# One transformer layer on one core: the last batch's tail cut by token tile, new written orders, and no matmuls on zeros in TensorE's gaps

## The chip, the cores and the metric

One core of a Trainium2 chip runs the whole program. Its engines (TensorE, VectorE, ScalarE, GpSimd, and SyncE for transfers) each run their own list of instructions in the written order and meet only through semaphores. The metric is device time in microseconds (us), lower is better.

## The reference

The input is 8 batches of 256 tokens by 256 channels. Attention has 16 heads of 16 channels, causal, with rotary mixing of q and k; the feed-forward part is one linear layer with ternary weights.

```python
x = x + attn(_layernorm(x), w_qkv, b_qkv, w_o, b_o)
x = x + ffn(_layernorm(x), weight, bias)
# attn: qkv = x @ w_qkv + b_qkv; q, k rotated; logits = q k^T / 4, causal; softmax; @ v; @ w_o + b_o
# ffn:  scale = mean|weight|; w_t = clip(round(weight / scale), -1, 1); x @ (w_t * scale)^T + bias
```

## The kernel before

Tokens lie in two tiles (T = 2) of 128 rows. A batch passes through these steps, each a small function that is called once for each batch in the list of its engine.

- The first normalisation: `first_statistics` (VectorE), `deviation` (GpSimd: variance plus epsilon to the power -0.5, and the shift), `first_normalise` (ScalarE), `xn_transpose` (TensorE). `xn_high` and `xn_low` split the result into a high and a low part, so that three matmuls of reduced precision make one product.
- `qk_project` (two halves of 12 matmuls) and `v_project` (12). `rope_products` (VectorE), `rope_sum` and `low_parts` (GpSimd or VectorE) and `high_parts` (ScalarE) rotate q and k and split them. SyncE's `move_high` and `move_low`, six transfers a batch, lay them out as `qk_rows`.
- `scores` (six a batch) writes logits to PSUM banks, and `maxima` reads them for the row maxima. Batch 0 has four banks for this, the others two. `split_maxima`, `maxima_transpose` and `max_t_copy` turn the maxima, and `move_maxima` brings them as two more rows into `qk_rows`.
- `scores_t` computes the logits again, transposed and with the maximum already subtracted. `exps` (ScalarE), `causal` (GpSimd) and `values` (TensorE, four groups, output in `pv_ps`) follow.
- The tail of a batch: `o_copy`, `o_transpose`, `normalise_attention`, `attn_transpose`, `attn_t_copy`, `attn_project`, `residual`, `second_statistics`, `deviation2`, `second_normalise`, `xn2_transpose`, `xn2_t_copy`, `xn2_low`, `ternary_linear`, `output`, `store`. Projection, second transpose and ternary linear all use the one bank `c_ps`; so `attn_project` of one batch waits until `output` of the batch before has read it.

The order is written out by hand for each engine, with batches interleaved: while batch b is in `scores_t`, batch b+1 is in `scores` and batch b+2 in the projections. SyncE issues its transfers in written order too, and waits for the source of each before it looks at the next.

TensorE also has matmuls on a tile of zeros whose result is never read: `busy_start` (8 and 4), `keep_busy` (5, 1, 5, 2, 5) around the first three batches' normalisation, and `busy_end` (4, 2, 12, 2) in the last tail.

Of the kernel before, what the change touches and what calls it, by code (L numbers as in the profile page):

```python
# [34 lines left out]
F32 = mybir.dt.float32  # L35
# [6 lines left out]
P = 128  # L42
# [45 lines left out]
def layer_kernel(nc, x, w_qkv, qk_b, v_b, w_o, b_o, w_f, b_f, consts, const_rows, out):  # L88
    ctx = ExitStack()
    with ctx:  # L90
# [156 lines left out]

        GROUP_FILLS = (4, 6, 10, FILLS)
# [27 lines left out]
        def _(sp):  # L276
# [36 lines left out]

            load_x(0)
# [18 lines left out]
            move_high(0, 1)  # L333
            move_low(0, 1)
            move_low(0, 0)
# [8 lines left out]
            move_low(2, 1)  # L344
            move_high(3, 0)
            move_low(3, 0)
            move_high(3, 1)
            move_maxima(1)
            move_low(3, 1)
            move_high(4, 0)  # L350
            move_high(4, 1)
            move_maxima(2)
            move_low(4, 1)
            move_low(4, 0)
# [5 lines left out]
            move_low(5, 1)  # L360
            store(1)
            move_high(6, 0)
            move_maxima(4)
            move_high(6, 1)
            move_low(6, 1)
            move_low(6, 0)
            move_maxima(5)
            move_high(7, 0)
            store(2)
            move_high(7, 1)  # L370
            move_low(7, 0)
            move_low(7, 1)
            move_maxima(6)
            store(3)
# [4 lines left out]
            store(7)  # L379
            sp.wait_ge(y_out, 16 * B)  # L380

        @block.gpsimd
        def _(pool):
# [43 lines left out]

            def add_bias2(d):
# [16 lines left out]
            low_value_weights()  # L445
            for i in range(SLOTS):
                nc.gpsimd.memset(v[i][:, :, :, HD:VW], 1.0).then_inc(v_ones, 1)
            nc.gpsimd.memset(ones[:], 1.0).then_inc(memsets, 1)
            deviation(1)
            add_bias(0)  # L450
            rope_sum(0, pool, 0)
            ternary_weights()
            deviation(2)
            rope_sum(1, pool, 0)
            rope_sum(1, pool, 1)
            deviation(3)
            low_parts(1, pool, 0)
            rope_sum(2, pool, 0)
            rope_sum(2, pool, 1)
            low_parts(2, pool, 0)  # L460
            deviation(4)
            causal(0, 0)
            rope_sum(3, pool, 0)
# [3 lines left out]
            low_parts(3, pool, 0)  # L467
# [3 lines left out]
            deviation(5)  # L471
# [6 lines left out]
            rope_sum(4, pool, 1)  # L478
            causal(1, 4)
            add_bias(1)  # L480
            causal(1, 5)
            deviation2(0)
            low_parts(4, pool, 0)
            add_bias2(0)
            causal(2, 0)
            deviation(7)
            causal(2, 1)
            causal(2, 2)
            causal(2, 3)
            causal(2, 4)  # L490
            rope_sum(5, pool, 0)
            causal(2, 5)
            low_parts(5, pool, 0)
            add_bias(2)
            rope_sum(5, pool, 1)
# [8 lines left out]
            rope_sum(6, pool, 0)  # L504
            add_bias(3)
            rope_sum(6, pool, 1)
            deviation2(2)
            low_parts(6, pool, 0)
            add_bias2(2)
            causal(4, 0)  # L510
            causal(4, 1)
            causal(4, 2)
            rope_sum(7, pool, 1)
            causal(4, 3)
            rope_sum(7, pool, 0)
            causal(4, 4)
            low_parts(7, pool, 0)
            causal(4, 5)
            add_bias(4)
            causal(5, 0)  # L520
            deviation2(3)
            causal(5, 1)
            add_bias2(3)
            causal(5, 2)
            causal(5, 3)
            causal(5, 4)
            add_bias(5)
            causal(5, 5)
            deviation2(4)
            causal(6, 0)  # L530
            add_bias2(4)
# [6 lines left out]
            deviation2(5)  # L538
            causal(7, 0)
            causal(7, 1)  # L540
            add_bias2(5)
# [7 lines left out]
            add_bias2(7)  # L549
            deviation2(7)  # L550

        @block.scalar
        def _(act):
# [75 lines left out]

            high_weights(0)  # L630
# [12 lines left out]
            xn_high(2)  # L643
            high_parts(1, 0)
            high_parts(1, 1)
            first_normalise(3)
            v_copy(2)
            max_t_copy(0)
            xn_high(3)
# [3 lines left out]
            first_normalise(4)  # L653
            exps(0, 1)
            exps(0, 2)
            exps(0, 3)
            high_parts(3, 0)
            exps(0, 4)
# [900 lines left out]
```

## Time and profile before

| what | value |
|---|---|
| time, median of 3 runs | 217.67 us (216.44 to 219.4) |
| the profiled execution | 217.96 us; span 216.2 us; mean granted clock 0.929 |
| PE (TensorE matmul) busy | 180.4 us, 83% of the span |
| DVE (VectorE) busy | 149.9 us, 69% |
| POOL (GpSimd) busy | 125.0 us, 58% |
| ACT (ScalarE) busy | 108.7 us, 50% |
| chain of waits by engine | PE 41%, DVE 19%, ACT 11%, POOL 9%, DMA 9%, issue 7% |

PE is TensorE's matmul row, PEld its weight loads, SPq a transfer's issue on SyncE. The clock is a share of full speed: 1.00 is 2.4 GHz, 0.50 is 1.2 GHz. A row's bracket gives how long the engine had been idle and what ended it. Durations of matmuls overlap, so that starts are the better measure of their pace.

### The profile page before, as it was taken

The numbers are of one execution on the slowest core, as the hardware profiler recorded it, in microseconds if no ns is written. First come the engines' busy times: TensorE is split into PE (matmuls) and PEld (weight loads), VectorE is DVE, ScalarE is ACT, GpSimd is POOL, SyncE is SP. The second block draws the span as 40 slices with busy tenths as digits, with TensorE's granted clock in tenths as the row PEclk, the third lists the DMA queues.
The fourth block names the chain that finished last, engine by engine and source line by source line (L and its number), as shares of the span: only waits on it lengthen the run. The fifth ranks groups of instructions, "written<-read, shape, count | busy, mean of one in ns | idle before, by whom it ended". The sixth has DMA issues, their size and how long they took to land.

```text
span 216.2 us, 4858 instructions
## 1 busy us (share of the span) xinstructions
PE 180.4 (83%) x1868; PEld 140.4 (65%) x1868; DVE 149.9 (69%) x329; ACT 108.7 (50%) x205; POOL 125.0 (58%) x212
## 2 busy tenths in 40 slices
PE   6299689589784998899988999899969989887843
PEld 1267559369554886688857976777857766655513
DVE  1839877997886689869966996879957663533411
ACT  3442234134664348484678236666754877924030
POOL 1924974064794149974597269459935847953130
PEclk9769999856999599999999999999999999999985
DMA  6999796709549000741066114704901001010101
GB/s 221 337 321 203 171 181 144 149 9 207 86 105 193 7 0 0 183 120 50 6 162 132 52 19 126 157 9 128 212 8 58 0 2 55 3 49 0 49 0 52
DMA packets 20423, 21.42 MB, mean 99 GB/s; under 512 B 1584, under 2 KB 19120, under 8 KB 20400
## 3 DMA queue, kind: packets, MB, share of 16 engines
q1 hardware_dynamic: 20112, 20.32, 39.6%
q10 hardware_dynamic: 288, 0.79, 1.0%
q8 instruction: 15, 0.25, 0.5%
q14 instruction: 8, 0.07, 0.1%
HBM read 4.59 MB, written 2.10 MB: 31 GB/s over the span
## 4 chain that ended last, share of the span: by engine, by line
PE 41%; DVE 19%; ACT 11%; POOL 9%; DMA 9%; issue 7%; SPq 2%; POOLq 0%; ACTq 0%; DVEq 0%
PE a_ps L1133 8%; DVE neg_max L851 7%; PE scoret_ps L1198 6%; ACT probs L588 5%; PE pv_ps L1222 4%; DMA qk_rows<-max_t 4%; PE c_ps L1241 4%; PE c_ps L1267 3%; PE score_ps L1172 3%; DMA qk_rows<-parts 3%; POOL roped L265 3%; DVE rope_s L832 3%; DVE rope_c L831 2%; PE score_ps L1166 2%; DMA xs<-in_x 2%
## 5 line engine op out<-in xcount | busy, mean ns | idle before, releaser
L851 DVE TENSOR_REDUCE neg_max<-score_ps 128x2 f32<-128x512 f32 (+1 forms) x90 | 57.6, 682 | 13.8 <-PE score_ps L1172 13.6
L588 ACT ACTIVATE probs<-scoret_ps 128x512 f32<-128x512 f32 x90 | 49.0, 599 | 33.2 <-PE scoret_ps L1198 31.9
L402 POOL TENSOR_SCALAR_AFFINE_SELECT probs<-probs 128x256 f32<-128x256 f32 (+1 forms) x96 | 45.1, 491 | 31.3 <-ACT probs L588 30.2
L265 POOL TENSOR_TENSOR roped<-rope_c,rope_s 128x512 f32<-128x512 f32 x15 | 19.5, 1306 | 20.0 <-DVE rope_s L832 20.0
L1198 PE MATMUL scoret_ps<-qk_rows 64*128 64x256 f32 (+1 forms) x240 | 24.7, 306 | 6.4 <-DMA qk_rows<-max_t 3.4
L1222 PE MATMUL pv_ps<-probs,v 128*32 128x128 f32 (+1 forms) x512 | 24.5, 329 | 1.5 <-ACT o_t L628 0.8
L1172 PE MATMUL score_ps<-qk_rows 62*128 62x128 f32 (+1 forms) x240 | 25.6, 314 | 0.0
L1198 PEld LDWEIGHTS scoret_ps<-qk_rows 64*128 64x128 f32 x240 | 17.8, 195 | 12.0 <-ACT probs L588 5.1
L1133 PE MATMUL a_ps<-xn_h,wqk_h 128*128 128x256 f32 x64 | 20.9, 326 | 0.8 <-DVE xn_l L880 0.8
L831 DVE SCALAR_TENSOR_TENSOR rope_c<-a_ps,qk_bias,const 128x256 f32<-128x256 f32 x32 | 15.2, 476 | 8.2 <-PE a_ps L1133 8.1
L1222 PEld LDWEIGHTS pv_ps<-probs,v 128*32 128x32 f32 x512 | 14.6, 109 | 9.3 <-issue 1.5
L1133 PE MATMUL a_ps<-xn_h,wqk_l 128*128 128x256 f32 x64 | 19.1, 298 | 0.0
L1133 PE MATMUL a_ps<-xn_l,wqk_h 128*128 128x256 f32 x64 | 19.0, 297 | 0.0
L1172 PEld LDWEIGHTS score_ps<-qk_rows 62*128 62x128 f32 x240 | 18.3, 202 | 0.3
L1166 PE MATMUL score_ps<-tri_bf,ident_bf 64*128 64x128 bf16 (+1 forms) x90 | 15.1, 249 | 3.7 <-DVE neg_max L851 1.9
L1241 PE MATMUL c_ps<-wo,attn_t 128*128 128x256 f32 x64 | 15.7, 389 | 1.6 <-DVE xs L901 1.4
L425 POOL TENSOR_TENSOR x_bias<-xs,linear_bias 128x512 f32<-128x512 f32 x8 | 10.3, 1282 | 10.9 <-DVE x L889 5.5
L1133 PEld LDWEIGHTS a_ps<-xn_h,wqk_h 128*128 128x128 f32 x64 | 13.4, 210 | 3.0 <-issue 2.3
L832 DVE SCALAR_TENSOR_TENSOR rope_s<-a_ps,qk_bias,const 128x256 f32<-128x256 f32 x32 | 15.2, 474 | 0.0
L598 ACT ACTIVATE xn<-x,shift,rstd 128x256 f32<-128x256 f32 x16 | 8.8, 600 | 12.4 <-POOL shift L393 12.2
L432 POOL TENSOR_TENSOR x_bias<-x,linear_bias 128x512 f32<-128x512 f32 x8 | 10.2, 1277 | 8.3 <-DVE x L889 8.3
L1166 PE MATMUL score_ps<-tri_bf,swap_bf 64*128 64x128 bf16 (+1 forms) x90 | 14.9, 249 | 0.0
(104 smaller groups left out, 381.4 us busy)
## 6 DMA issues: line engine op xcount, KB each, us to landing
qk_rows<-parts SPq DMA_DIRECT2D x48, 256.0 KB, 4.2
xs<-in_x SPq DMA_DIRECT2D x8, 256.0 KB, 6.3
out_y<-xs SPq DMA_DIRECT2D x8, 256.0 KB, 2.5
qk_rows<-spare_r SPq DMA_DIRECT2D x6, 256.0 KB, 8.5
wqkv<-in_w_qkv ACTq DMA_DIRECT2D x2, 384.0 KB, 4.0
spare<-in_rows SPq DMA_DIRECT2D x1, 512.0 KB, 6.0
const<-in_consts SPq DMA_DIRECT2D x1, 256.0 KB, 5.4
wo<-in_w_o SPq DMA_DIRECT2D x1, 256.0 KB, 6.3
```

Of the source, the lines that this page charges most:

```text
L265: eng.tensor_tensor(roped[:, s], rope_c[:, s], rope_s[:, s], ALU.add if s else ALU.subtract).then_inc(rope_made[s], 1)
L402: nc.gpsimd.affine_select(out=blk, in_=blk, compare_op=ALU.is_ge, fill=0.0, base=0, pattern=[[0, blk.shape[1]], [1, P]], channel_multiplie ...
L588: nc.scalar.activation(probs[n // 6][:, n % 6, :], exp_banks(b, m)[n % 2][:], ACT.Exp, scale=HD ** -0.5).then_inc(exp_done, 1)
L831: nc.vector.scalar_tensor_tensor(rope_c[:, s, w], src, bias, cos, ALU.add, ALU.mult)
L832: last = nc.vector.scalar_tensor_tensor(rope_s[:, 1 - s, w], src, bias, sin, ALU.add, ALU.mult)
L851: nc.vector.tensor_reduce(neg_max[a % 2][:, t, r, pairs.start:pairs.stop], max_banks(a, m)[r][:].rearrange("p (h k) -> p h k", k=keys), AX ...
L1133: last = mm(dst, wpart[:, c, cols], xpart[:, c, :], start=c == 0 and xpart is xn_h and wpart is wqk_h, stop=c == C - 1 and xpart is xn_l)
L1166: mm(diagonal, (ident_bf if i == r else swap_bf)[rows, :], tri_bf[rows, 0:len(pairs), :], start=i == 0, stop=False, skip_group_check=True)
L1172: last = mm(dst[:, i * keys:(i + 1) * keys], rows[:, 0, t * P:(t + 1) * P], rows[:, 1, 0:keys], start=False, stop=u == pairs[-1], skip_gro ...
L1198: last = mm(dst[:, i * width:(i + 1) * width], rows[:, 1, t * P:(t + 1) * P], rows[:, 0, t * P:S], start=True, stop=True)
L1222: last = mm(pv_ps[VW * i:VW * (i + 1), base + t * P:base + S], v[c % SLOTS][:, t, 4 * g + i, :], src, start=t == 0, stop=t == 1)
L1241: last = mm(c_ps[:, cols], src_t[:, c, t * P:(t + 1) * P], w[:, c, :], start=c == 0, stop=c == C - 1)
```

## The change

First, the last batch's steps behind `values` work on one token tile at a time, in functions named `..._tile(t)`, with PSUM banks of their own for each tile (`TAIL_BANKS`); the result is stored in two transfers. Second, the written order of all five engines is changed from the first batch on. Third, `keep_busy` and the calls of `busy_end` are gone; `busy_start` stays. No other matmul is removed or added.

```diff
+        LAST = B - 1
+        TAIL_BANKS = dict(attn=(a1_ps, scoret_ps[0]), project=(score_ps[1], scoret_ps[1]), xn2=(a0_ps, pv_ps), ffn=(a1_ps, scoret_ps[0]))
...
+            def store_tile(t):
+                wait(sp, y_made, LAST + 2 + t)
+                sp.dma_start(out[LAST, t * P:(t + 1) * P], xs[:, LAST, t]).then_inc(y_out, 16)
...
+            def add_bias_tile(t):
+
+                wait(pool, x2_made, LAST + t + 1)
+                wait(pool, y_made, LAST + 1)
+                nc.gpsimd.tensor_tensor(x2_bias[:, t], x2[:, t], linear_bias[:, 1], ALU.add).then_inc(x2_bias_made, 1)
+
+            def deviation_tile(t):
+
+                wait(pool, var2_made, LAST + t + 1)
+                wait(pool, xn2_made, LAST)
+                nc.gpsimd.tensor_scalar(rstd2[:, 0, t:t + 1], mean_var2[:, t, 1:2], 1.0, EPS, ALU.mult,
+                                        ALU.add).then_inc(rstd2_step, 1)
...
-            add_bias2(7)
-            deviation2(7)
+            add_bias_tile(0)
+            deviation_tile(0)
+            deviation_tile(1)
+            add_bias_tile(1)
...
             o_copy(7, 0)
-            o_copy(7, 1)
             second_normalise(6)
+            o_copy_tile(0)
+            o_copy_tile(1)
             xn2_t_copy(6)
-            attn_t_copy(7)
-            second_normalise(7)
-            xn2_t_copy(7)
+            attn_t_copy_tile(0)
+            attn_t_copy_tile(1)
+            second_normalise_tile(0)
+            second_normalise_tile(1)
+            xn2_t_copy_tile(0)
+            xn2_t_copy_tile(1)
...
+            xn2_low(6)
             normalise_attention(7, 0)
             normalise_attention(7, 1)
-            xn2_low(6)
             output(6)
-            residual(7)
-            second_statistics(7)
-            xn2_low(7)
-            output(7)
+            residual_tile(0)
+            statistics_tile(0)
+            residual_tile(1)
+            statistics_tile(1)
+            xn2_low_tile(0)
+            xn2_low_tile(1)
+            output_tile(0)
+            output_tile(1)
...
+            def attn_project_tile(t):
+                wait(pe, attnt_made, LAST + t + 1)
+                wait(pe, y_made, LAST + 1)
+                for c in range(C):
+                    last = mm(TAIL_BANKS["project"][t][:, 0:D], attn_t[:, c, t * P:(t + 1) * P], wo[:, c, :], start=c == 0,
+                              stop=c == C - 1)
+                last.then_inc(proj_ps, 1)
...
             busy_start(4)
-            keep_busy(5)
             qk_project(0, 0)
...
-            ternary_transpose()
             v_project(1, rope_mul, 3)
-            keep_busy(2)
             xn_transpose(2, rope_mul, 4)
-            keep_busy(5)
+            ternary_transpose()
             qk_project(2, 0, v_made, 2)
```

Three places of the new order. **VectorE at the start**: between the split of the q and k weights (`wqk_l`) and the first rotary products (`rope_c`), before:

```order
L786 TENSOR_TENSOR wqk_l<-wqkv,wqk_h 128x512
L839 COPY v_bias_cols<-v_bias 128x256
L775 BN_STATS stats<-xs 128x6 x2
L778 BN_AGGR mean_var<-stats 128x2 x2
L880 TENSOR_TENSOR xn_l<-a_ps,xn_h 128x512
L831 SCALAR_TENSOR_TENSOR rope_c<-a_ps,qk_bias,const 128x256
```

and now:

```order
L842 TENSOR_TENSOR wqk_l<-wqkv,wqk_h 128x512
L831 BN_STATS stats<-xs 128x6 x2
L834 BN_AGGR mean_var<-stats 128x2 x2
L936 TENSOR_TENSOR xn_l<-a_ps,xn_h 128x512
L895 COPY v_bias_cols<-v_bias 128x256
L831 BN_STATS stats<-xs 128x6 x2
L834 BN_AGGR mean_var<-stats 128x2 x2
L887 SCALAR_TENSOR_TENSOR rope_c<-a_ps,qk_bias,const 128x256
```

The copy of the value bias (`v_bias_cols`) stands behind `xn_low(0)` instead of in front of it, and batch 2's statistics come earlier.

**SyncE's queue from batch 0's maxima to batch 2's** (`parts` are the q and k rows, `max_t` the maxima), before:

```order
L304 DMA qk_rows<-max_t 2x8x256 x2
L286 DMA qk_rows<-parts 16x16x256 x10
L304 DMA qk_rows<-max_t 2x8x256 x2
L286 DMA qk_rows<-parts 16x16x256 x4
L304 DMA qk_rows<-max_t 2x8x256 x2
```

and now:

```order
L308 DMA qk_rows<-max_t 2x8x256 x2
L290 DMA qk_rows<-parts 16x16x256 x6
L308 DMA qk_rows<-max_t 2x8x256 x2
L290 DMA qk_rows<-parts 16x16x256 x6
L308 DMA qk_rows<-max_t 2x8x256 x2
```

Batch 1's maxima used to follow four of batch 3's row transfers; now none of batch 3's stands in front of them.

**TensorE behind the last `values`**, before (the first rows turn batch 7's attention output, `c_ps<-const,xn` is batch 6's second transpose, `L1267` its ternary linear):

```order
L1232 MATMUL a_ps<-const,o_t 128x128 x4
L1232 MATMUL pv_ps<-const,o_t 128x128 x4
L1090 MATMUL score_ps<-zeros_bf 128x512 x4
L1074 MATMUL c_ps<-const,xn 128x128 x4
L1074 MATMUL pv_ps<-const,attn 128x128 x4
L1090 MATMUL score_ps<-zeros_bf 128x512 x2
L1267 MATMUL c_ps<-wf_t,xn_h 128x256
L1267 MATMUL c_ps<-wf_t,xn_l 128x256
```

and now:

```order
L1163 MATMUL c_ps<-const,xn 128x128 x4
L1363 MATMUL a_ps<-const,o_t 128x128 x4
L1363 MATMUL pv_ps<-const,o_t 128x128 x4
L1351 MATMUL c_ps<-wf_t,xn_h 128x256
L1351 MATMUL c_ps<-wf_t,xn_l 128x256
```

Batch 6's transpose and ternary linear have moved ahead of batch 7's attention transpose, and the end of the list, from batch 7's attention transposes on, reads:

```order
L1369 MATMUL a_ps<-const,attn 128x128 x2
L1369 MATMUL scoret_ps<-const,attn 128x128 x2
L1380 MATMUL score_ps<-wo,attn_t 128x256 x2
L1380 MATMUL scoret_ps<-wo,attn_t 128x256 x2
L1369 MATMUL a_ps<-const,xn 128x128 x2
L1369 MATMUL pv_ps<-const,xn 128x128 x2
```

with four ternary matmuls for each tile behind it.

## Rows read from the trace of the kernel before

**Rows 1.** Stages: us; busy (count) of PE, PEld, DVE, ACT, POOL; clock; DMA.

```profile
8.00:14.60 6.60, 5.36 (x16) 3.01 (x17) 3.78 (x6) 3.66 (x6) 4.23 (x10) 0.50 1.07 348
14.60:35.40 20.80, 17.70 (x140) 14.73 (x139) 15.01 (x39) 6.75 (x13) 14.29 (x16) 0.99 0.85 177
35.40:43.90 8.50, 5.26 (x56) 4.22 (x56) 8.43 (x17) 0.59 (x1) 0.00 (x0) 0.90 0.75 165
43.90:52.20 8.30, 7.96 (x50) 6.92 (x51) 6.55 (x16) 4.26 (x8) 5.86 (x9) 0.50 0.42 94
67.00:70.00 3.00, 0.15 (x4) 0.06 (x2) 1.89 (x3) 0.90 (x2) 1.40 (x4) 0.91 0.95 186
70.00:76.10 6.10, 6.10 (x41) 5.33 (x42) 3.65 (x8) 2.14 (x4) 1.21 (x3) 0.50 0.03 7
76.10:180.00 103.90, 96.15 (x1149) 77.79 (x1151) 83.86 (x177) 63.82 (x125) 68.80 (x115) 1.00 0.32 77
208.70:216.20 7.50, 3.37 (x14) 2.35 (x14) 1.44 (x2) 0.59 (x1) 0.00 (x0) 0.55 0.11 37
```

**Rows 2.** Waits of PE from 76 to 180 us: total, times, longest.

```profile
PE score_ps L1166 <- DMA qk_rows<-parts: 1.8, 1, 1.8
```

**Rows 3.** Timeline, start: start, us, engine, line, operation [idle before <-releaser].

```profile
8.64 2.33 DVE L839 COPY v_bias_cols<-v_bias 128x256 f32<-128x256 f32 x1 [0.71 <-DMA v_bias<-in_b_v]
10.89 0.73 DVE L775 BATCH_NORM_STATS2 stats<-xs 128x6 f32<-128x256 f32 x2
11.55 0.29 DVE L778 BATCH_NORM_AGGREGATE mean_var<-stats 128x2 f32<-128x6 f32 x2
26.96 0.66 PE L1074 MATMUL c_ps<-const,wf_up 128*128 128x128 f32 x4 [1.31 <-POOL wf_up L412]
30.00 2.49 POOL L265 TENSOR_TENSOR roped<-rope_c,rope_s 128x512 f32<-128x512 f32 x2 [1.40 <-DVE rope_s L832]
35.46 0.68 DVE L851 TENSOR_REDUCE neg_max<-score_ps 128x4 f32<-128x512 f32 x1
```

**Rows 4.** Stage of batch 1's maxima; columns as in rows 1.

```profile
45.60:62.45 16.85, 14.45 (x152) 11.52 (x156) 13.85 (x30) 10.31 (x19) 12.66 (x20) 0.80 0.50 98
```

**Rows 5.** Timeline of TensorE, batch 1's transposed scores.

```profile
69.94 0.80 PE L1198 MATMUL scoret_ps<-qk_rows 64*128 64x256 f32 x4 [2.85 <-DMA qk_rows<-max_t]
```

**Rows 6.** Chain of waits, batches 1 and 2: start, us, what.

```profile
65.12 4.78 DMA qk_rows<-max_t
87.85 3.29 DMA qk_rows<-max_t
```

**Rows 7.** Timeline of the last batch's tail.

```profile
195.11 0.59 ACT L628 COPY o_t<-pv_ps 128x512 f32<-128x512 f32 x1 [1.71 <-PE pv_ps L1222]
195.59 1.09 ACT L598 ACTIVATE xn<-x,shift,rstd 128x256 f32<-128x256 f32 x2
201.80 1.97 PE L1241 MATMUL c_ps<-wo,attn_t 128*128 128x256 f32 x8 [0.93 <-DVE xs L901]
204.58 1.27 POOL L432 TENSOR_TENSOR x_bias<-x,linear_bias 128x512 f32<-128x512 f32 x1 [8.28 <-DVE x L889]
206.21 0.70 POOL L390 TENSOR_TENSOR rstd<-rstd,minus_half 128x2 f32<-128x2 f32 x1
208.69 0.66 PE L1074 MATMUL c_ps<-const,xn 128*128 128x128 f32 x4 [2.33 <-ACT xn L598]
212.92 0.75 DVE L901 SCALAR_TENSOR_TENSOR xs<-c_ps,wf_scale,x_bias 128x512 f32<-128x512 f32 x1 [2.23 <-PE c_ps L1267]
```

**Rows 8.** Chain of waits in the tail: the ternary linear twice.

```profile
199.70 1.19 PE c_ps L1267 x8
210.84 2.06 PE c_ps L1267 x8
```

**Rows 9.** Timeline: operations of half width.

```profile
18.29 0.42 DVE L844 TENSOR_TENSOR linear_bias<-c_ps,linear_bias 128x256 f32<-128x256 f32 x1
44.31 0.36 ACT L574 COPY max_t<-a_ps 32x256 f32<-32x256 f32 x1 [4.69 <-PE a_ps L1182]
```

More of the change, by code:

```diff
@@ L470, in _ @@
             causal(0, 5)
-            deviation(5)
+            low_parts(3, pool, 0)
             deviation(6)
@@ L680, in _ @@
             exps(2, 0)
+            high_parts(4, 1)
             xn2_t_copy(0)
@@ L986, in _ @@
             rope_products(5, 0)
+            rope_products(5, 1)
             maxima(4, 0)
-            rope_products(5, 1)
-            maxima(4, 1)
             residual(1)
             second_statistics(1)
+            maxima(4, 1)
             maxima(4, 2)
+            low_parts(5, dve, 1)
             maxima(4, 3)
-            low_parts(5, dve, 1)
             maxima(4, 4)
+            xn_low(6)
             xn2_low(1)
-            xn_low(6)
             maxima(4, 5)
-            output(1)
+            split_maxima(4)
             normalise_attention(2, 0)
@@ L1005, in _ @@
             maxima(5, 1)
-            split_maxima(4)
+            output(1)
+            maxima(5, 2)
+            low_parts(6, dve, 1)
             residual(2)
+            maxima(5, 3)
             second_statistics(2)
-            maxima(5, 2)
-            maxima(5, 3)
-            low_parts(6, dve, 1)
+            xn_low(7)
             maxima(5, 4)
-            xn_low(7)
+            normalise_attention(3, 0)
+            normalise_attention(3, 1)
             xn2_low(2)
@@ L1031, in _ @@
             normalise_attention(4, 1)
+            xn2_low(3)
             maxima(6, 5)
             split_maxima(6)
-            xn2_low(3)
+            output(3)
             maxima(7, 0)
-            output(3)
-            maxima(7, 1)
             residual(4)
             second_statistics(4)
+            maxima(7, 1)
             maxima(7, 2)
@@ L1080, in busy_start @@
                     mm(c_ps[:], zeros_bf[:, 0:P], zeros_bf[:], start=True, stop=True)
-            def keep_busy(count):
-                for _ in range(count):
-                    mm(scoret_ps[0][:], zeros_bf[:, 0:P], zeros_bf[:], start=True, stop=True)
             def busy_end(count):
@@ L1318, in _ @@
+            values(0, 0)
+            scores_t(0, 3)
+            scores(1, 5)
+            values(0, 1)
+            scores_t(0, 4)
+            xn_transpose(4, rope_mul, 8)
+            scores(2, 0)
+            maxima_transpose(1, rope_mul, 7)
             scores_t(0, 5)
             values(0, 2)
-            scores(2, 0)
-            maxima_transpose(1, rope_mul, 7)
+            scores(2, 1)
             values(0, 3)
+            scores(2, 2)
+            scores_t(1, 0)
             v_project(3, maxt_made, 2)
-            scores(2, 1)
```

423 lines of the change are left out of this document (244 added, 179 removed).

## The prediction

> **What bounds the kernel now.** I read the stages first [rows 1]: TensorE's busy time against the window, and its clock. From 76 to 180 us TensorE is busy 96.15 of 103.9 us at full clock, and the longest single wait in it is 1.8 us, on batch 7's rows [rows 2]. There TensorE is the bound and little can be had. Elsewhere it is not. Three stretches run at 1.2 GHz: 8 to 14.6, 43.9 to 52.2 and 70 to 76.1 us. The third begins after a stretch in which TensorE was nearly idle (67 to 70 us: 0.15 busy of 3), and the second behind one in which VectorE, with batch 0's maxima, is busy 8.43 of 8.5 us and TensorE 5.26. Then I read the timelines of the start, of batch 1 and of the tail, for what ends each wait, and the chain of waits for the transfers. In the tail one step follows another on five engines and little runs beside them: a saved us is a us off the end.
>
> The sum is made against the profiled execution, 217.96 us (span 216.2), 0.3 above the median of 217.67.
>
> **The start (-1.5).** VectorE's copy of the value bias, 2.33 us, stands before batch 1's statistics and `xn_low(0)` [rows 3]; now it stands behind both. TensorE can then begin the first projection at about 12.05, right behind `busy_start`'s last matmul and in the same stretch of low clock, where `keep_busy(5)` held it until 13.6. 12 matmuls at that clock take 2.6 to 3.1 us (8 take 2.06, at full clock 1.19, rows 8), so rotary products begin near 15.05 instead of 16: -0.95. The second gain is batch 1's second product. It stood behind `ternary_copy`, for which TensorE and then VectorE waited on GpSimd's ternary weights (1.31 us on TensorE alone, rows 3); now it comes before. What is late next is GpSimd: three fills of `v` now stand between its first rotary sum and the ternary weights, so its two sums for batch 1, which took 2.49 from 30.0 on [rows 3], end near 31.4 instead of 32.5. Batch 2's first products follow them (four of 0.4, rows 9), then batch 5's statistics, new at this place (0.95 from first to last, as batch 1's in rows 3), so batch 0's maxima begin at 33.95 instead of 35.46 [rows 3]: -1.5. Bounds: -2.5, if the statistics hide, and +1, if the low clock lasts longer. Removing the 18 `keep_busy` by itself I cost at nothing: each group stood in front of work that waited for VectorE anyway. That cover is gone if the clock falls; this is a rival below.
>
> **Batch 1's maxima (-2.0).** Batch 0's maxima and their split follow as before. From batch 1's first maximum to its split, 16.85 us, VectorE works 13.85 [rows 4], so 3.0 us are gaps, in which it waits for projections at half clock and for scores. The new order puts batch 1's fifth maximum between the two halves of `rope_products` for batch 3, and one batch's statistics less in this stretch (0.95, already paid at the start). With 1 us of the gaps filled that is -2. Bounds: 0 if the maxima wait for scores instead, -4 if all gaps close.
>
> **The wait for batch 1's maxima (-1.5, -3.05, +1.05).** `scores_t(1, 0)` waited 2.85 us [rows 5] for two small transfers, which took 4.78 us behind batch 3's row transfers; batch 2's took 3.29 [rows 6]. SyncE now issues no row transfer of batch 3 ahead of them: -1.5. The price is that batch 3's rows can't be issued before batch 1's maxima are there; some 10 us of TensorE's list (24 projection matmuls and a dozen score steps among it) lie between these and `scores(3, 0)`, so I cost it at nothing. With 1.3 us of idling left instead of 3 I take it that the clock holds, and then 70 to 76.1 us, 6.1 us full of work at 1.2 GHz [rows 1], gives half back: -3.05. Given back is what has been moved behind the wait: `v_project(3)`, 12 matmuls at the pace of 8 in 1.19 [rows 8], less one short `scores`, +1.05. Bounds for all three: -5.9 (the wait gone altogether and nothing given back) and +1 (the wait stays).
>
> **From 76 to 180 us (0).** The same matmuls in another order on a full engine. Between -3 (the wait on batch 7's rows and a little of the other 6 us goes) and +4 (half of the 7.75 us in which TensorE idles comes once more, since the lead brings VectorE, busy 83.86 of 103.9, nearer to its limit). SyncE's other moves lie here: `store(2)` now stands ahead of batch 7's first rows and waits for `output(2)`, which follows the first maximum of batch 6; `store(3)` stands ahead of batch 6's maxima. Both sources come from VectorE's list close to what is queued behind them; I cost that at nothing, and it belongs to the +4.
>
> **The tail (-4.7).** From `values(7, 3)`, done at 195.1 [rows 7]. ScalarE first runs batch 6's normalisation (1.09, rows 7) and then two half copies of `o_t`, 0.36 each by the nearest short copy [rows 9]: 196.9. Then `xn2_t_copy(6)` to 197.5 (0.59 as a whole copy, rows 7), `xn2_low(6)` to 198.2, and only then VectorE normalises batch 7's attention (a reciprocal and a half-width product, 0.7 a tile), to 199.5. Queued behind it is `output(6)`, done at 200.25 (0.75), since the ternary linear now ends at 199.45 where it ended at 200.9 [rows 8]. The projection waits for that output still, and begins at 200.4 instead of 201.80 [rows 7]. Its two tiles take 0.98 each (1.97 for both): 202.4. The second tile's residual (0.42, rows 9) and statistics end at 203.5.
>
> GpSimd is late next. It ran the 1.27 us `x2_bias` before the deviation [rows 7]; now half of that, then two deviations in a row. The power took 0.70 for two columns and I take 0.70 for one also, as so small an operation is nearly all fixed cost (bounds 0.35 and 0.70); with its two neighbours 1.35 a tile. Tile 0: 202.55 to 203.9, tile 1: 205.25. ScalarE's half normalisation ends at 205.85. ScalarE's list holds tile 0's cast back behind it, so tile 0 gains nothing here. The second transposes of tile 1 end at 206.2, the casts at 206.2 and 206.6, `xn_l` at 206.65 and 207.1, four ternary matmuls for each tile at low clock (half of 2.06 and less latency) at 207.6 and 208.45, the last half output at 208.95. The store took 2.5 (216.2 less 212.92 and 0.75); I keep it for half the size. End of span 211.45 instead of 216.2: -4.7. Bounds: -6, if the power takes 0.35 and the clock stays up, and -2.4 (a rival below).
>
> Sum: 217.96 - 1.5 - 2.0 - 1.5 - 3.05 + 1.05 + 0 - 4.7 = 206.3 us.
>
> **The rivals.** *The lead of the middle is eaten.* Batch 3's rows, issued later, or another wait between 60 and 180 us takes back what batches 0 and 1 gain behind the start. For it: five in-order lists moved at once, and VectorE is full through batch 0's maxima. Against: the margin for those rows. Only start and tail remain: 217.96 - 1.5 - 4.7 = 211.8.
>
> *The clock falls before the last projection.* Without the `busy_end` matmuls TensorE pauses several times between 195 and 200 us. In the old tail the clock fell at about 208.7, after 2.33 us of idling [rows 1, 7]. If it falls before the projection, that takes 1.97 more and the attention transposes 0.3: 208.6.
>
> *The clock stays low at the start (the slower side).* `keep_busy` stood exactly where TensorE waits for a normalisation. If, without it, the clock stays at 1.2 GHz through the nine projections of batches 0 to 2, their 108 matmuls cost 0.109 us more each (2.06 less 1.19, by 8, rows 8), 11.7 us; the gains of start and batch 1 and the clock's 3.05 are gone, and -0.45 and -4.7 remain: 224.5. It decides from 47 slow matmuls on, which eat the 5.15 that are left; from about 85 the kernel is over 2% slower. Against: from 14.6 to 35.4 TensorE is busy 17.70 of 20.80 us, zero matmuls included, far above the 0.15 of 3 that stood before the fall at 70 [rows 1]. The Trainium skill (TensorE: Matmul & The Clock Gate, section "A second HAM failure mode: psum-queue depth-cycling") says that short pauses between groups of matmuls, if frequent, make the clock swing between its levels; by that rule this rival would be the likely case. The trace so far speaks against it: the clock kept full speed through the pause of 1.31 us [rows 3].
>
> *The new orders do harm.* The middle loses its lead and the +4 comes: 211.8 + 4 = 215.8, no difference.
>
> **How the numbers follow.** Chances: forecast 0.47, lead eaten 0.22, clock in the tail 0.13, low clock at the start 0.07, harm 0.11. Predicted: 206.3. A measurement of this kernel tells about 2% from no change, that is, 213.3 and 222.0. Below 213.3 lie the forecast, the clock in the tail, and most of the eaten lead: 0.82, and 0.78 with its upper bounds taken off; slower 0.06, since the third rival can stop short of 85 matmuls; the rest 0.16. The range takes in the first three cases: down to 202.5, where middle and tail come out at half of what their better bounds hold, and up to 213.0, the eaten lead with most of the start's gain gone too.
>
> **What would show it.** After: batch 0's first maximum near 34 us; batch 1's split near 59; the wait before `scores_t(1, 0)` at most 1.5 us and full clock from about 52 to 200; from the end of the last `values` to the end of the span 16.3 us, where it is 21.1 now. The prediction is wrong if TensorE idles for over 2 us at a time between 60 and 180, or the clock is low between 15 and 35.

## The result

The changed kernel takes **203.22 us**, the median of 4 runs (203.11 to 203.81), and the kernel before, beside it, 218.53 (216.44 to 220.09): a ratio of 0.933, 95% interval 0.925 to 0.942. The prediction was 206.3, in a range of 202.5 to 213.0. Ratios, here and below, leave out executions that took over 1.5% longer than the shortest one of their kernel. The profiled execution took 203.19 us, 14.8 less than before's 217.96; its span is 201.4.

### The profile page after: what moved, and what is told of

Same layout as the page of the kernel before. It is cut to its first block, busy times and chain, and to the rows that moved or that the text cites. A ratio compares the mean times of both kernels' runs of the same rounds, so it can differ in the third digit from the quotient of the medians.

```text
span 201.4 us, 4803 instructions
## 1 busy us (share of the span) xinstructions
PE 170.5 (85%) x1830; PEld 136.1 (68%) x1830; DVE 147.0 (73%) x332; ACT 108.1 (54%) x208; POOL 125.7 (62%) x215
## 4 chain that ended last, share of the span: by engine, by line
PE 46%; DVE 19%; POOL 16%; ACT 8%; issue 8%; DMA 2%; POOLq 0%; DVEq 0%; ACTq 0%
PE a_ps L1217 14%; DVE neg_max L907 9%; PE scoret_ps L1282 5%; PE score_ps L1256 4%; POOL roped L269 4%; PE c_ps L1325 4%; ACT probs L618 4%; PE pv_ps L1306 3%; POOL probs L411 3%; PE score_ps L1250 3%; PE c_ps L1351 3%; DVE rope_s L888 2%; DMA xs<-in_x 2%; PE pv_ps L1163 2%; POOL x_bias L434 2%
## 5 line engine op out<-in xcount | busy, mean ns | idle before, releaser
L618 ACT ACTIVATE probs<-scoret_ps 128x512 f32<-128x512 f32 x90 | 49.0, 599 | 24.9 <-PE scoret_ps L1282 24.8
L1306 PE MATMUL pv_ps<-probs,v 128*32 128x128 f32 (+1 forms) x512 | 25.2, 330 | 1.2 <-ACT o_t L658 0.8
L1282 PE MATMUL scoret_ps<-qk_rows 64*128 64x256 f32 (+1 forms) x240 | 24.2, 300 | 1.3 <-ACT probs L618 1.1
L1282 PEld LDWEIGHTS scoret_ps<-qk_rows 64*128 64x128 f32 x240 | 17.1, 188 | 7.4 <-issue 3.8
L1217 PE MATMUL a_ps<-xn_h,wqk_l 128*128 128x256 f32 x64 | 19.8, 309 | 0.0
L1217 PE MATMUL a_ps<-xn_l,wqk_h 128*128 128x256 f32 x64 | 19.7, 308 | 0.0
L1217 PEld LDWEIGHTS a_ps<-xn_h,wqk_h 128*128 128x128 f32 x64 | 14.0, 218 | 4.9 <-issue 3.9
L434 POOL TENSOR_TENSOR x_bias<-xs,linear_bias 128x512 f32<-128x512 f32 x8 | 10.3, 1284 | 8.3 <-DVE x L945 5.4
L1250 PE MATMUL score_ps<-tri_bf,swap_bf 64*128 64x128 bf16 (+1 forms) x90 | 14.6, 246 | 0.0
L1325 PE MATMUL c_ps<-wo,attn_t 128*128 128x256 f32 x56 | 13.8, 389 | 0.5 <-DVE xs L957 0.5
L1217 PEld LDWEIGHTS a_ps<-xn_h,wqk_l 128*128 128x128 f32 x64 | 14.0, 219 | 0.0
L1217 PEld LDWEIGHTS a_ps<-xn_l,wqk_h 128*128 128x128 f32 x64 | 13.9, 217 | 0.0
```

The source lines that it names most:

```text
L618: nc.scalar.activation(probs[n // 6][:, n % 6, :], exp_banks(b, m)[n % 2][:], ACT.Exp, scale=HD ** -0.5).then_inc(exp_done, 1)
L1217: last = mm(dst, wpart[:, c, cols], xpart[:, c, :], start=c == 0 and xpart is xn_h and wpart is wqk_h, stop=c == C - 1 and xpart is xn_l)
L1250: mm(diagonal, (ident_bf if i == r else swap_bf)[rows, :], tri_bf[rows, 0:len(pairs), :], start=i == 0, stop=False, skip_group_check=True)
L1282: last = mm(dst[:, i * width:(i + 1) * width], rows[:, 1, t * P:(t + 1) * P], rows[:, 0, t * P:S], start=True, stop=True)
L1306: last = mm(pv_ps[VW * i:VW * (i + 1), base + t * P:base + S], v[c % SLOTS][:, t, 4 * g + i, :], src, start=t == 0, stop=t == 1)
L1325: last = mm(c_ps[:, cols], src_t[:, c, t * P:(t + 1) * P], w[:, c, :], start=c == 0, stop=c == C - 1)
```

## The profile after

The stages of the changed kernel, columns as in [rows 1], with two stretches of its own (the fourth at the start, the last at the end):

```profile
8.00:14.60 6.60, 5.35 (x21) 4.08 (x22) 2.74 (x10) 3.62 (x6) 4.18 (x11) 0.51 1.03 354
35.40:43.90 8.50, 4.07 (x49) 2.89 (x50) 8.43 (x17) 0.95 (x2) 0.00 (x0) 0.88 0.87 166
43.90:52.20 8.30, 7.14 (x48) 5.85 (x48) 5.95 (x13) 3.58 (x7) 5.86 (x9) 0.51 0.43 99
20.60:24.80 4.20, 3.50 (x17) 3.53 (x17) 3.32 (x9) 2.13 (x4) 4.20 (x6) 0.59 1.09 210
67.00:70.00 3.00, 1.96 (x30) 1.68 (x27) 2.93 (x8) 2.35 (x6) 1.25 (x3) 1.00 1.14 219
70.00:76.10 6.10, 5.98 (x66) 5.37 (x64) 5.96 (x17) 2.81 (x7) 1.63 (x4) 1.00 0.24 47
76.10:180.00 103.90, 99.12 (x1191) 79.49 (x1190) 79.36 (x169) 69.61 (x137) 75.45 (x128) 1.00 0.35 77
194.00:201.40 7.40, 3.22 (x12) 2.32 (x12) 1.82 (x4) 1.75 (x4) 1.67 (x4) 0.60 0.10 35
```

The hole at 67 to 70 us and the half clock behind it are gone: both stretches are at 1.00 now. From 76.1 to 180 TensorE idles 4.8 us where it idled 7.75. Still at 1.2 GHz are 8 to 14.6 us and the stretch behind batch 0's maxima, and a new one has come at 20.6 to 24.8. This last one is not always there: in a second profile of the same kernel (the run "again" below) the clock is full in it:

```profile
20.00:26.00 6.00, 4.74 (x36) 4.40 (x37) 5.47 (x15) 2.04 (x4) 5.92 (x6) 1.00 1.09 214
```

Timelines of the changed kernel (columns as in [rows 3]; SPq is a transfer's issue): batch 0's first maximum, batch 1's split, batch 1's maxima and batch 3's rows on SyncE, and batch 1's first transposed scores:

```profile
34.06 1.26 DVE L907 TENSOR_REDUCE neg_max<-score_ps 128x4 f32<-128x512 f32 x2
59.72 0.18 DVE L915 CAST max_parts<-neg_max 128x32 fp32r<-128x32 f32 x1
61.33 1.38 SPq L308 DMA_DIRECT2D qk_rows<-max_t  x2
62.98 4.61 SPq L290 DMA_DIRECT2D qk_rows<-parts  x6
64.64 0.40 PE L1282 MATMUL scoret_ps<-qk_rows 64*128 64x256 f32 x4
```

The last row has no bracket: TensorE did not wait at all for batch 1's maxima, where it waited 2.85 us [rows 5]. On SyncE in the kernel before, batch 2's last row transfers and four of batch 3's stood ahead of them (ten in the first row):

```profile
47.77 16.59 SPq L286 DMA_DIRECT2D qk_rows<-parts  x10
64.41 1.38 SPq L304 DMA_DIRECT2D qk_rows<-max_t  x2
```

Where the lead over before stands later is read at equal work. The first row is before from 76.1 us to the end of `values(7, 3)`, the second after, from the point where TensorE has as much work left to the same end:

```profile
76.10:195.06 118.96, 109.48 (x1325) 87.45 (x1323) 88.93 (x191) 73.91 (x144) 81.20 (x140) 1.00 0.29 70
```

```profile
69.60:184.75 115.15, 109.46 (x1324) 87.74 (x1322) 87.39 (x190) 73.41 (x143) 79.89 (x139) 1.00 0.34 75
```

So the lead is 76.1 - 69.6 = 6.5 us there, and 195.06 - 184.75 = 10.3 at the last `values`: 3.8 us of idling have gone between. Waits of TensorE over this part (total, times, longest), before from 76 to 180 us, beside the one of [rows 2], and then after from 78 to 180:

```profile
PE scoret_ps L1198 <- DMA qk_rows<-max_t: 0.5, 1, 0.5
PE a_ps L1182 <- DVE max_parts L861: 1.0, 2, 0.7
```

```profile
PE scoret_ps L1282 <- ACT probs L618: 1.1, 2, 0.8
PE score_ps L1250 <- DVE neg_max L907: 0.8, 2, 0.4
```

No wait for a transfer is on after's list any more, neither the 1.8 us of [rows 2] nor one for maxima; what is left are short waits for ScalarE, VectorE and GpSimd, none over 0.8 us.

The same two parts, taken from each kernel's split of batch 1's maxima on (62.45 and 59.72 us):

```profile
62.45:195.06 132.61, 120.12 (x1430) 96.22 (x1422) 98.38 (x210) 79.66 (x154) 86.90 (x153) 0.97 0.32 75
```

```profile
59.72:184.75 125.03, 117.66 (x1438) 94.12 (x1438) 95.77 (x206) 80.98 (x158) 88.08 (x153) 1.00 0.36 79
```

That is 7.6 us less behind the split.

The tail of the changed kernel, from `values(7, 3)` on:

```profile
183.24 1.51 PE L1306 MATMUL pv_ps<-probs,v 128*32 128x256 f32 x32 [0.80 <-ACT o_t L658]
190.22 1.10 PE L1380 MATMUL score_ps<-wo,attn_t 128*128 128x256 f32 x4 [0.50 <-ACT attn_t L668]
193.38 0.18 DVE L979 BATCH_NORM_AGGREGATE mean_var<-stats 128x2 f32<-128x6 f32 x1
194.25 0.56 POOL L450 TENSOR_TENSOR rstd<-rstd,minus_half 128x1 f32<-128x1 f32 x1
194.57 0.44 PE L1369 MATMUL a_ps<-const,xn 128*128 128x128 f32 x2 [2.38 <-ACT xn L673]
195.86 0.69 PE L1369 MATMUL pv_ps<-const,xn 128*128 128x128 f32 x2 [0.85 <-ACT xn L673]
198.34 0.41 PE L1393 MATMUL scoret_ps<-wf_t,xn_l 128*128 128x256 f32 x1
198.80 0.48 DVE L993 SCALAR_TENSOR_TENSOR xs<-scoret_ps,wf_scale,x_bias 128x256 f32<-128x256 f32 x1 [0.42 <-PE scoret_ps L1393]
```

From the end of `values(7, 3)` to the end of the span it is 201.4 - 184.75 = 16.65 us, where it was 216.2 - 195.06 = 21.14 [rows 7]. The pause of 2.38 us ahead of the second transposes is still there [rows 7: 2.33], and the clock falls behind it: 0.60 on average from 194 us on, as it fell in the old tail.

## The experiments

Three theories had to be told apart: that the parts add as the prediction sums them; that one of them (one line on SyncE, or the tail) makes nearly all; and that the matmuls on zeros had held something up or kept something going. Each time stands beside the kernel before on the same chip.

**The tail alone.** The old lists of all engines, `keep_busy` among them, up to batch 7's values; from there the new tail.

> The orders and keep_busy of the kernel before up to the last values; behind it the new tail by token tile, without busy_end. Theory (the tail is worth 4.5 us and nothing else in it matters): 4 to 5 us below before, 16.5 us from the end of the last values to the end of the span. Rival (the clock falls without busy_end): only about 2 us below, clock low in the last projection.

212.67 us (212.19 to 213.24), before 217.42: ratio 0.976, 0.969 to 0.983. From the end of `values(7, 3)` (194.58) to the end of the span (211.2) it is 16.6 us. The tail's term is right and stands by itself; the wait for batch 1's maxima (2.82) and the clock of 0.50 from 70 to 76.1 are as in the kernel before.

**No zeros.** The kernel before without its 38 matmuls of `keep_busy` (18) and `busy_end` (20; the expectation says 36 in all). The calls that go, in short:

```
-            keep_busy(5) / (1) / (5) / (2) / (5)
-            busy_end(4) / (2) / (12) / (2)
```

> The kernel before without the 36 matmuls of keep_busy and busy_end, nothing else changed. Theory (they stand in gaps that other engines set): within 1 us of before, although the clock may fall near 21 us as it does in the changed kernel. Rival (the clock stays low through the projections of batches 0 to 2): 5 to 12 us slower.

216.61 us (215.38 to 220.65): ratio 1.005, 0.998 to 1.013, no difference that is clear of the noise. Its start, a stage and batch 0's first maximum:

```profile
14.60:35.40 20.80, 14.58 (x124) 13.34 (x123) 16.40 (x42) 6.74 (x13) 14.33 (x16) 1.00 0.84 176
33.85 1.28 DVE L851 TENSOR_REDUCE neg_max<-score_ps 128x4 f32<-128x512 f32 x2
```

The rival of a low clock at the start falls: 1.00 with 14.58 us of work instead of 17.70, zeros included [rows 1].

**Old orders, then new.** The old lists up to batch 2's maxima, behind that the new order and the new tail.

> Each engine's list as before up to batch 2's maxima (about 86 us), behind it the changed kernel's order and tail; keep_busy stays. Theory (the order behind batch 2 is worth some 3 us, the tail 4.5): 7 to 8.5 us below before. Rival (all the lead of the middle is made before 77 us): 4.5 us below.

213.78 us (210.39 to 214.2): ratio 0.973, 0.960 to 0.986. No more than the tail alone gives; the theory's 7 to 8.5 us did not come. From batch 2's maxima to the end of `values(7, 3)` its profile has 195.51 - 86.79 = 108.7 us, before 195.06 - 86.76 = 108.3. That does not say that the later order is worth nothing, for the joint of the two orders makes a pause of its own. TensorE waits there for batch 2's maxima 2.0 us, where it waited 0.5 in before:

```profile
PE scoret_ps L1287 <- DMA qk_rows<-max_t: 2.0, 1, 2.0
```

Behind it the clock falls: 0.89 on average from 90 to 105 us, that is, 3.3 us at 1.2 GHz. An estimate from these numbers: 1.5 us of waiting and 1.6 of clock are lost at the joint, so that the later order would be worth some 2.7 us without it. The single times spread by 4 us, and the profile is of the longest.

**New order, then old.** The reverse: new lists up to batch 2's maxima, then the old order, then the new tail.

> The changed kernel's order up to batch 2's maxima (about 77 us), behind it the old order up to the last values, then the new tail. Theory (start, batch 1's maxima, the kept clock: some 7 us): 11 to 12.5 us below before. Rival (the old order behind it gives the lead back, as it was written for a later start): 5 to 8 us below.

207.62 us (207.06 to 209.43): ratio 0.955, 0.945 to 0.964, between the theory's number and the rival's. There is no wait for batch 1's maxima. Against the changed kernel it is 2.0 us late at batch 2's maxima (78.46 and 76.48) and 4.9 at the end of `values(7, 3)`: the new order behind 77 us is worth 2.9 us here. The 2.0 us lie ahead of that, where both have the same lists: the stretch at 1.2 GHz behind batch 0's maxima lasted longer in this execution, and batch 1's split came at 61.7 us instead of 59.7.

**Zeros in the wait.** The kernel before, with TensorE kept at work through its wait for batch 1's maxima:

```
+            fill_wait(12)      # 12 matmuls on zeros into scoret_ps[0]
             scores_t(1, 0)
```

> The kernel before, with 12 matmuls on zeros put into TensorE's list right ahead of scores_t(1, 0), where it waits 2.85 us for batch 1's maxima at about 67 to 70 us; nothing else differs. Theory (the clock's term of the prediction stands by itself): the granted clock stays full through 70 to 76.1 us, and half of these 6.1 us comes back: span 3 us shorter, 2 to 3.5. Rival (VectorE or the transfers set the pace behind 70 us anyway): the clock is full there and the time within 1 us of before's.

215.02 us (213.15 to 217.01), before 217.66: ratio 0.985, 0.975 to 0.996. In its profile:

```profile
67.47 2.54 PE L1090 MATMUL scoret_ps<-zeros_bf 128*128 128x512 bf16 x11 [0.16 <-issue]
70.16 0.50 PE L1203 MATMUL scoret_ps<-qk_rows 64*128 64x256 f32 x4 [0.15 <-DMA qk_rows<-max_t]
...
70.00:76.10 6.10, 5.59 (x63) 4.78 (x63) 4.75 (x11) 2.74 (x6) 2.04 (x4) 1.00 0.03 8
```

The maxima are as late as ever (70.16), but the clock is full behind them, and four transposed scores take 0.50 us instead of 0.80 [rows 5]. Batch 7's maxima come at 173.8 instead of 176.4 us: 2.6 us for the clock alone (2.9 counted from batch 1's split, which came 0.2 later), near the 3.05 of the prediction. The profiled execution took 217.01 us all the same: in its tail, `busy_end` and all, the clock fell before the last projection, whose eight matmuls took 3.61 us instead of 1.97 [rows 7].

**One line forward.** The kernel before, with one line of SyncE's list moved:

```
+            move_maxima(1)
             move_high(3, 0)
             move_low(3, 0)
             move_high(3, 1)
-            move_maxima(1)
```

> The kernel before, with one line moved: move_maxima(1) stands ahead of batch 3's row transfers in SyncE's list. Theory (the transfers of batch 3's rows are what makes the maxima late): the wait ahead of scores_t(1, 0) shrinks from 2.85 us to 1 to 1.5, and the clock holds behind it: 2.5 to 4.5 us faster. If the wait shrinks but the clock falls all the same: 1 to 1.5. Rival (the wait comes from when the maxima are split, 62.45 us, and batch 3's rows come late instead): under 0.5 us, with a wait for rows ahead of scores(3, 0).

212.97 us (212.12 to 213.16), before 217.66: ratio 0.983, 0.976 to 0.990. The issue of the maxima and TensorE's wait:

```profile
62.98 1.38 SPq L304 DMA_DIRECT2D qk_rows<-max_t  x2
66.02 0.51 PE L1198 MATMUL scoret_ps<-qk_rows 64*128 64x256 f32 x4 [0.34 <-DMA qk_rows<-max_t]
```

The wait goes from 2.85 to 0.34 us, and the clock is 1.00 from 67 to 76.1. At the end of `values(7, 3)` (188.34) this profile is 6.7 us ahead of before's; 2.5 of it are the wait, about 2.9 the clock, and 1.3 an earlier split of batch 1 (61.16), 0.8 of which batch 0's first maximum already had (34.67); this line can't have made them. The maxima were not issued any sooner after their split (1.8 us, before 2.0); what batch 3's rows ahead of them had cost is the way: from the issue to the transposed scores it is 3.0 us here and 5.5 in before. No wait for batch 3's rows took their place.

**One line back.** The changed kernel with `move_maxima(1)` behind the first two of batch 3's four moves (two, not three as the expectation has it):

```
-            move_maxima(1)
             move_high(3, 0)
             move_high(3, 1)
+            move_maxima(1)
             move_low(3, 1)
             move_low(3, 0)
```

> The kernel after, with one line moved back: move_maxima(1) stands behind three of batch 3's four row moves, as in the kernel before. Theory (it was the order in SyncE's list that took the wait away): a wait of 1 to 2.5 us for the maxima comes back ahead of scores_t(1, 0), and the kernel is 1 to 2.5 us slower, 4 or more if the clock falls behind it. Rival (the maxima are ready early enough in the new order whatever the queue does): no wait over 0.5 us, and within 0.7 us of 203.2.

209.56 us (208.97 to 211.19): ratio 0.970, 0.960 to 0.979, some 6 us more than the changed kernel. The issue of the maxima, TensorE's wait, and the two stages around it:

```profile
64.92 1.38 SPq L308 DMA_DIRECT2D qk_rows<-max_t  x2
69.00 0.80 PE L1282 MATMUL scoret_ps<-qk_rows 64*128 64x256 f32 x4 [3.52 <-DMA qk_rows<-max_t]
...
67.00:70.00 3.00, 1.00 (x5) 0.78 (x6) 0.97 (x4) 0.11 (x1) 0.00 (x0) 0.50 0.88 194
70.00:76.10 6.10, 5.21 (x44) 4.70 (x45) 2.48 (x4) 3.48 (x7) 2.05 (x4) 0.71 0.42 83
```

A wait of 3.52 us, and behind it the clock at 1.2 GHz for over half of the 6.1 us (a mean of 0.71). Here the maxima were turned at 61.6 us, and SyncE issued them only at 64.92, since it still waited for the source of a row transfer of batch 3 ahead of them. Batch 7's maxima come at 172.4 instead of 166.1 us. One line of a transfer queue undoes over a third of the whole gain.

**The changed kernel again**, as a measure for the next two.

> The kernel after, unchanged, as the measure for the other two kernels on this chip: within 0.7 us of 203.2. If the length of the stretch at 1.2 GHz behind batch 0's maxima (43.9 to 52.2 us in the first profile of it) differs between executions, single times up to 3 us longer are to be seen too, with a lower mean clock.

203.9 us, before 217.91: ratio 0.941, 0.934 to 0.948. The times reach from 203.35 to 208.25 us. Its clock did not fall between 20 and 26 us (shown above), with the same lists.

**Zeros back at the start.** The changed kernel with 12 of the 18 matmuls of `keep_busy` put back (1, 5, 2 and 4 at four places).

> The kernel after, with 12 of the 18 matmuls on zeros of keep_busy put back in the start: 1 ahead of xn_transpose(1), 5 ahead of qk_project(1, 0), 2 ahead of xn_transpose(2), 4 ahead of qk_project(2, 0). Theory (GpSimd's list sets the pace there: ternary weights, then batch 1's sums): the clock no longer falls between 20 and 26 us, and batch 0's first maximum still comes at 33.8 to 34.3 us; time within 0.5 us of the kernel after beside it. Rival (the fall cost time): the first maximum at 33 or earlier, 0.8 to 1.5 us faster.

205.18 us (203.97 to 206.83), beside the 203.9: ratio to before 0.946, 0.939 to 0.953. Not faster. Batch 0's first maximum, here and in the changed kernel run again beside it:

```profile
34.62 0.69 DVE L907 TENSOR_REDUCE neg_max<-score_ps 128x4 f32<-128x512 f32 x1 [0.51 <-PE score_ps L1261]
```

```profile
33.60 1.29 DVE L907 TENSOR_REDUCE neg_max<-score_ps 128x4 f32<-128x512 f32 x2 [0.45 <-PE score_ps L1256]
```

The clock did not fall between 20 and 26 us, but nor did it in the run beside it, so that the two don't show what the fall costs. Against the first profile of the changed kernel, where it did fall (34.06), neither brings the 0.8 to 1.5 us of the rival. The profiled execution here took 206.83 us: its stretch at 1.2 GHz behind batch 0's maxima, where nothing had been edited, lasted beyond 57 us, and batch 1's split came at 63.2 us instead of 60.2 beside it.

**Zeros in batch 0's maxima.** The changed kernel, with 24 matmuls on zeros in what stretch at 1.2 GHz is left in the middle:

```
+            fill(4)  ahead of scores(0, 4)      +  fill(2)  ahead of scores(0, 5)
+            fill(9)  ahead of maxima_transpose(0)
+            fill(4)  ahead of scores(1, 1)      +  fill(5)  ahead of scores(1, 2)
```

> The kernel after, with 24 matmuls on zeros in the waits of batch 0's maxima and behind them: 4 ahead of scores(0, 4), 2 ahead of scores(0, 5), 9 ahead of maxima_transpose(0), 4 ahead of scores(1, 1), 5 ahead of scores(1, 2). Theory (what is left at 1.2 GHz in the middle, 42 to 52 us, holds VectorE up there: it works 5.95 of 8.3 us): the clock stays full, batch 1's split comes 1.5 to 2.5 us earlier than 59.7, and the kernel is 1 to 2.5 us faster than the kernel after beside it, with a smaller spread. Rival (VectorE's own work and the transfers of the maxima set the pace): full clock, and within 0.5 us.

202.03 us (201.43 to 204.42): ratio 0.934, 0.927 to 0.942. In its profile:

```profile
35.40:43.90 8.50, 7.17 (x62) 3.93 (x62) 8.43 (x18) 0.95 (x2) 0.09 (x1) 1.00 0.97 184
43.90:52.20 8.30, 8.30 (x83) 6.23 (x84) 6.76 (x14) 4.26 (x9) 5.88 (x10) 1.00 0.42 103
```

The clock holds, VectorE works 6.76 of the 8.3 us instead of 5.95, and batch 1's split comes at 58.6 us, 1.1 earlier than in the changed kernel and 1.6 earlier than in its second profile (60.2). The gain of 1.9 us between the medians is of the size expected, but the two intervals overlap, and the spread did not get smaller.

**Zeros in the tail.** The changed kernel with 13 matmuls on zeros around the last transposes (9, 2 and 2).

> The kernel after, with 13 matmuls on zeros in the tail: 9 ahead of xn2_transpose_tile(0), 2 ahead of xn2_transpose_tile(1), 2 ahead of ternary_linear_tile(0). Theory (the last steps run at half clock since TensorE idles 2.4 us ahead of them): the clock stays full to the last ternary matmul, whose 8 and the second transposes then take 0.6 to 1.0 us less: 202.3 to 202.7. Rival (other engines' steps set the end, or the zeros stand in the way): within 0.3 us of 203.2, or slower by up to 0.4.

204.44 us (203.24 to 206.64): ratio 0.943, 0.936 to 0.950. The time shows no gain. The tail does: from the start of the projection to the end it takes 203.3 - 192.88 = 10.4 us, in the changed kernel 201.4 - 190.22 = 11.2. It was lost before the tail, where nothing had been edited:

```profile
52.20:67.00 14.80, 13.80 (x164) 10.33 (x164) 10.60 (x24) 8.62 (x17) 8.55 (x13) 0.81 0.35 63
```

Here the clock stayed at 1.2 GHz to beyond 57 us, where in the profile of the changed kernel it was full from 52.2 on.

**All of it.** The 24 matmuls in the middle, 12 in the tail, and `add_bias_tile(0)` behind both deviations on GpSimd.

> The kernel after, with the 24 matmuls on zeros of hold_clock in the middle, 12 in the tail (8, 2 and 2 at the places of tail_zeros), and add_bias_tile(0) moved behind both deviation_tile steps in GpSimd's list. If the gains add: 202.0 of hold_clock, less 0.7 for the tail at full clock (10.4 us from the projection's start to the end instead of 11.2), less 0.2 for the bias step out of the way of the first deviation: 201.1, between 200.5 and 202. If the tail's gain is lost to the zeros standing in its way, 202 to 202.7.

202.0 us (199.92 to 203.06), before 215.91: ratio 0.931, 0.925 to 0.938. Its profile has full clock throughout and a span of 199.4 us. From the projection on:

```profile
189.04:199.40 10.36, 6.68 (x31) 4.00 (x32) 3.88 (x10) 1.83 (x4) 3.40 (x8) 1.00 0.14 51
```

It has the lowest ratio and the shortest single time, but its interval overlaps that of the changed kernel: faster than before for certain, faster than the changed kernel by some 1 to 2 us in the profiles, which the times don't settle. The moved bias step shows nothing by itself: 10.36 us here, 10.4 with the zeros in the tail alone.

## Why the prediction was right, and where it was not

At equal work, against the profiled execution of before, the 14.8 us are:

| step | predicted | measured |
|---|---|---|
| start, to batch 0's first maximum | -1.5 | -1.4 (35.46 to 34.06) |
| batch 1's maxima, to the split | -2.0 | -1.3 (62.45 to 59.72, less 1.4) |
| wait, clock and deferral, to 76.1 us of before | -3.5 | -3.8 (6.5 less 2.7) |
| from there to the last `values` | 0 | -3.8 |
| tail | -4.7 | -4.5 |

How firm these numbers are differs. The tail is 16.4 to 16.7 us in every profile that has it without zeros. From batch 1's split to batch 7's maxima, the length hardly depends on the execution:

| kernel | split of batch 1 to maxima of batch 7 |
|---|---|
| before; with the new tail; without zeros | 114.0; 113.7; 113.5 |
| zeros in the wait | 111.1 |
| one line forward | 108.5 |
| all six profiles with the changed kernel's middle | 106.3 to 106.4 |
| one line back | 112.0 |

So the 7.6 us behind the split are firm, and one line of SyncE's list makes 5.4 of them. Ahead of the split it is otherwise: there the profiles with the new lists have it anywhere from 59.7 to 63.2 us (58.6 with the clock held), and those with the old lists from 60.6 to 62.7. The first two rows of the table hold for this pair of profiles; what start and batch 1's maxima are worth on average is not settled.

**The start** came out as worked out in this pair of profiles, the path too: GpSimd's sums end at 31.4 us, batch 2's first products follow at 31.6. But both of these executions had the low clock from 8 to 14.6 us. In the other profiles the first maximum comes at 35.2 to 35.7 us with the old start where that stretch is at half clock, and at 33.85 (without zeros) and 34.67 where it is at full clock; with the new start it comes at 33.6 to 34.7 either way. A gain at full clock is not shown. Removing `keep_busy` was costed at nothing, and the times bear that out: without the zeros the kernel before is no slower, with them the changed one is no faster. The sign that was to prove the prediction wrong, a low clock between 15 and 35 us, did appear, at 20.6 to 24.8, and cost little: the second profile, without it and with a higher clock at the start, has the first maximum 0.5 us earlier. That sign was badly chosen: this low clock fell where GpSimd's list set the pace.

**Batch 1's maxima** were mis-sized, -1.3 for -2.0. One batch's statistics less came as forecast (VectorE works 12.85 us there instead of 13.85); of the 3.0 us of gaps one was to close, and 2.6 are left. The half clock from 43.9 to 52.2 us kept VectorE waiting there (5.95 busy of 8.3), as the run that held the clock shows.

**The wait.** Mechanism and sum were right, and nearly the parts. By the windows from the split and from the equal point on, TensorE idles 1.7 us in this part instead of 3.0 (-1.3, forecast -1.5): the wait for the maxima went altogether, and three waits for VectorE's reading of score banks came, 1.7 us in all. Taking the 6.1 us of half clock as 3.05 of work, that term came as forecast, and the work in the part grew from 7.6 us to 8.2 (+0.6, forecast +1.05). The line on SyncE alone takes 2.5 of the 2.85 us out of the kernel before. That the clock holds if this pause goes was the step with the highest price, and three runs show it: with zeros in the pause, with one line forward, and, the other way, with that line put back.

**From 76 to 180 us** is the step that failed in size: it stood at 0, with a better bound of -3, and measured -3.8. I took the stretch for full, 96.15 of 103.9 us, and let the 7.75 us of idling stand. Nearly half of these were waits for transfers and splits (batch 7's rows 1.8 [rows 2], batch 2's maxima 0.5, `maxima_transpose` 1.0), late things that a better order has ready in time, and not TensorE's limit; they make 3.3 of the 3.8 us that went. Which line of the order does it is not settled: the new order behind batch 2's maxima gives 2.9 us with the new first part, and the run with the old one loses what it brings in the pause at the joint. That the time still lies in the range, 0.7 us above its lower end, is owed to the width that half of the better bounds gave it, and not to the sum.

**The tail.** The sum is right to 0.2 us, with small errors that cancel: the power took 0.56 us for one column (taken: 0.70), the second transposes of tile 1 were at half clock and took 0.69 us (0.35 were left for them; tile 0's, at full clock, took 0.44), and from the end of the last output to the end of the span it is shorter (199.28 to 201.4, where 2.5 was taken). The projection waits for `output(6)` as forecast, though its tiles have banks of their own: `attn_project_tile` still has that wait (`y_made`), and `output(6)` ends at 190.08 us, just ahead of the projection (190.22). Its row names the copy of the transposed attention, but the first tile's copy had ended at 189.91:

```profile
189.33 0.75 DVE L957 SCALAR_TENSOR_TENSOR xs<-c_ps,wf_scale,x_bias 128x512 f32<-128x512 f32 x1
189.54 0.37 ACT L668 COPY attn_t<-a_ps 128x256 f32<-128x256 f32 x1 [2.32 <-PE a_ps L1369]
```

So little can be gained by dropping that wait, 0.2 us at most; no run tried it.

**The rivals.** "The lead is eaten" and "the orders do harm" are refuted by the lead, which grows behind 76 us. In the changed kernel the clock fell before the last transposes, as in the old tail, and not before the projection; that it can fall there the run with zeros in the wait shows, in the old tail and with `busy_end` (3.61 us for the projection). The low clock at the start is refuted by the run without zeros. The Trainium skill (TensorE: Matmul & The Clock Gate, section "A second HAM failure mode: psum-queue depth-cycling") has the clock swing under frequent short pauses. One such swing is in the changed kernel (20.6 to 24.8 us, behind pauses of 0.65 and 1.49 us) and not in its second profile; the run without zeros has none from 14.6 to 35.4, so the rule does not decide here.

## What to carry to other kernels

Of a pause of the engine that bounds a kernel, count what comes behind it too: the 2.85 us here cost over 5, since the clock fell to 1.2 GHz behind them, and one line in a transfer queue gave them back or took them, while a dozen matmuls on zeros in the pause gave back the clock's half. The small transfers behind larger ones were late in two ways: SyncE waited for the larger ones' sources before it issued them (3 us, one line back), and once issued they took longer (5.5 us to the transposed scores instead of 3.0, one line forward). Matmuls on zeros paid here ahead of TensorE's own work (zeros in the wait), and not where another engine set the pace (the run without zeros). Before a gain is put down to an order, see how much its start and end move from one execution to the next: here only the part behind batch 1's split and the tail were steady. And idling inside a stretch that looks full (93% busy) should be read wait by wait before it is put at nothing: small waits for transfers can go when the order before them gets better.

## What had not been expected of the hardware

The stretch at 1.2 GHz behind batch 0's maxima does not have one length: in the profile of the changed kernel the clock is full again from 52.2 us on, and in the run with zeros in the tail, whose lists are the same up to there, it is so only after 57, though TensorE was busy without a break for the last seven of these:

```profile
50.00:57.00 7.00, 7.00 (x42) 6.43 (x41) 5.29 (x13) 1.09 (x2) 1.78 (x4) 0.50 1.04 202
```

With one and the same program the kernel before ran from 213.3 to 219.6 us on one chip. A change of 1 us that leaves such a stretch in is hard to measure here.

The first stretch is no different: from 8 to 14.6 us the mean clock is 0.51 in one profile of the changed kernel and 0.74 in the other, and 1.00 in the run with zeros in the tail, which has the same lists there.

The copy of the value bias, 2.33 us at its old place [rows 3], took 0.28 us at its new one, 3 us later. All six profiles with the old place have 2.3 to 2.9 us, and in each the copy ends 0.15 us behind the last of an unbroken run of GpSimd's instructions (10.97 and 10.82 us in before); all eight with the new place have 0.28, with GpSimd idle beside it. So it looks held up by GpSimd's work; no run tests that by itself.

```profile
11.63 0.28 DVE L895 COPY v_bias_cols<-v_bias 128x256 f32<-128x256 f32 x1
```
